# Attention followed by a channel-mixing FFN on eight cores: FFN weights rounded to bf16 in DRAM ahead of time and loaded from there

**Profiler page.** One profiled execution on the slowest core, in us unless ns is written; L12 is line 12 of the kernel. 1 busy time (PEld: TensorE's weight loads), 2 busy tenths in 40 slices (PEclk: granted clock), 3 DMA queues, 4 the chain that ended last, 5 costly groups with the idle time before them and its releaser, 6 DMA issues.

```text
span 771.1 us, 15725 instructions; the slowest of 8 cores (748.7 to 771.1 us)
## 1 busy us (share of the span) xinstructions
PE 617.9 (80%) x4595; PEld 331.8 (43%) x4680; DVE 555.8 (72%) x1140; ACT 539.1 (70%) x1060; POOL 205.9 (27%) x173
## 2 busy tenths in 40 slices
PE   1477778888898899999999998405999898796993
PEld 0233345455555554555555554203554343342441
DVE  3453388989989999888888988329739939949233
ACT  2124288888889988998898888413987495594673
POOL 3450111321331233223312332500103321302214
PEclk9998999999999999999999999856799899898897
DMA  6998186876677587878776686998935073260502
GB/s 147 171 198 141 35 143 114 172 147 132 130 165 140 112 168 135 158 140 156 158 154 126 149 171 107 165 206 92 220 65 190 13 243 103 62 184 34 184 3 109
DMA packets 201826, 104.91 MB, mean 136 GB/s; under 512 B 181008, under 2 KB 184208, under 8 KB 201744
## 3 DMA queue, kind: packets, MB, share of 16 engines
q1 hardware_dynamic: 194128, 89.23, 53.6%
q0 software_dynamic: 7616, 14.68, 11.9%
HBM read 56.70 MB, written 17.30 MB: 96 GB/s over the span
## 4 chain that ended last, share of the span: by engine, by line
PE 41%; DVE 17%; issue 11%; DVEq 9%; DMA 9%; ACT 6%; POOL 3%; SPq 2%; ACTq 1%; POOLq 0%
PE PS L453 17%; PE PS L562 5%; PE PS L472 5%; DMA wbig<-wqkv 5%; PE PS L591 4%; DVE sneg L652 4%; PE PS L603 3%; DVEq L722 3%; DVEq L702 3%; PE PS L493 2%; DMA x2spill<-xb 2%; ACT Pn L811 2%; DVE tmpAB L633 2%; DVE tmpAB L630 2%; SPq L379 2%
## 5 line engine op out<-in xcount | busy, mean ns | idle before, releaser
L811 ACT ACTIVATE Pn<-sneg,nm 128x640 bf16<-128x640 f32 (+1 forms) x272 | 220.9, 814 | 55.1 <-DVE nm L652 41.7
L652 DVE CUSTOM_DVE_ANT_0 sneg<-PS,mqs 128x640 f32<-128x640 f32 (+1 forms) x272 | 216.9, 813 | 53.9 <-PE PS L472 47.7
L453 PE MATMUL PS<-wbig,xll 128*128 128x512 bf16 x741 | 178.1, 381 | 10.1 <-DVE tmpAB L633 8.5
L967 POOL TENSOR_TENSOR kqnat<-tmpAB 128x512 bf16<-128x512 f32 x74 | 94.2, 1274 | 314.4 <-DVE tmpAB L633 309.5
L472 PE MATMUL PS<-kT,qEO 128*128 128x128 bf16 (+3 forms) x641 | 112.5, 278 | 34.6 <-DVE nm L652 33.3
L453 PEld LDWEIGHTS PS<-wbig,xll 128*128 128x128 bf16 x768 | 70.0, 98 | 85.6 <-issue 14.0
L472 PEld LDWEIGHTS PS<-kT,qEO 128*128 128x128 bf16 x656 | 55.1, 99 | 73.2 <-issue 40.3
L493 PE MATMUL PS<-v_nat,PT 128*128 128x64 bf16 x1344 | 63.1, 195 | 9.8 <-DMA PT<-Pn 9.8
L562 PE MATMUL PS<-wout_b,oTs 128*128 128x512 bf16 x253 | 64.7, 394 | 2.9 <-ACT t L902 0.8
L630 DVE TENSOR_TENSOR tmpAB<-PS,sb_tabs 128x512 f32<-128x512 f32 x74 | 50.8, 686 | 19.5 <-PE PS L453 18.4
L493 PEld LDWEIGHTS PS<-v_nat,PT 128*128 128x128 bf16 x1344 | 54.0, 100 | 21.3 <-issue 10.3
(11 more groups left out here) (83 smaller groups left out, 911.4 us busy)
## 6 DMA issues: line engine op xcount, KB each, us to landing
xb<-x_ext SPq DMA_DIRECT2D x20, 512.0 KB, 4.4
x2spill<-xb SPq DMA_DIRECT2D x17, 512.0 KB, 2.9
wbig<-wqkv POOLq DMA_DIRECT2D x12, 512.0 KB, 21.5
kT<-x2spill SPq DMA_DIRECT2D x9, 512.0 KB, 6.8
out<-kT SPq DMA_DIRECT2D x9, 512.0 KB, 4.3
tmpAB<-x2spill SPq DMA_DIRECT2D x8, 512.0 KB, 7.2
v_nat<-x2spill SPq DMA_DIRECT2D x7, 512.0 KB, 8.7
out<-v_nat SPq DMA_DIRECT2D x7, 512.0 KB, 3.1
```

What stands on the lines that cost most here:

```text
L453: last = pe.matmul(PSf[:, col:col + 512], xlt_part(t, c * 128, 128), wslice(base, c, lo, 512), start=(c == 0), stop=(c == 7))
L652: ve.tensor_tensor_reduce(out=sneg[:, dst + lo:dst + 640], in0=PSf[:, col + lo:col + 640], in1=mqs[:, mcol + lo:mcol + 640], scale=-0.125, ...
L811: sc.activation(Pn[:, dst + lo:dst + 640], sneg[:, src + lo:src + 640], AF.Exp, bias=nm[:, hc:hc + 1], scale=-1.0, accum_out=rs[:, hc:hc + ...
L967: gp.tensor_tensor(dst[:, (i % 2) * 512:(i % 2) * 512 + 512], tmpA[:, toff:toff + 512], tmpB[:, toff:toff + 512], ALU.add).then_inc(S["nat ...
```

**Timings so far.**

| what | value |
|---|---|
| time before, median of 3 | 770.66 us (769.71 to 772.07) |
| profiled execution: its time, its span | 772.61 us, 771.1 us |
| the eight cores' spans | 748.7 to 771.1 us |
| PE, DVE, ACT, POOL busy | 617.9, 555.8, 539.1, 205.9 us |
| attention tile in steady state (starts of its projections in the chain, 421.54 to 446.82) | 25.3 us |
| PE waits for `PT<-Pn` from 100 to 460 us | none listed |
| transposing DMA, issue to landing, median from 100 to 460 us | 3.5 us |
| `x2spill<-xb`, issue to landing, median | 2.9 us |
| `xb<-x_ext` (512 KB), issue to landing, median | 4.4 us |
| first load of `wk`, of `wr`, of `wv` on GpSimd | 476.7, 489.0, 492.3 us |
| first FFN product in the chain (L591) | 548.10 us |

**Computes.**

```python
# x: (4, 4096, 1024) f32; 16 heads of 64, causal window of 512
x = x + _layernorm(attn(_layernorm(x), w_qkv, w_out))       # rope on q and k
# FFN, on y = _layernorm(x)
y_prev = y shifted by one token
xr = mu_r * y + (1.0 - mu_r) * y_prev
xk = mu_k * y + (1.0 - mu_k) * y_prev
r = sigmoid(einsum('btc,dc->btd', xr, W_r))
k_act = square(relu(einsum('btc,dc->btd', xk, W_k)))
x = x + _layernorm(r * einsum('btc,dc->btd', k_act, W_v))
```

**Modification.** Over the attention tiles GpSimd issues 24 DMAs, one every 8 slots from slot 78, each of which reads 128 rows of one FFN matrix in f32 and writes them in bf16 to a DRAM buffer `wff`. SyncE, whose queue also carries the transposing DMAs, then loads `wbig` from `wff` in 12 chunks of 512 KB, each matrix in four chunks 6 slots apart. The casting loads on GpSimd are gone. Many slots of the table are set anew by one to a few slots.

```diff
+WF_SLOT = {"wfk": 303, "wfr": 310, "wfv": 320}      # was 298, 314, 317
+WF_STEP = 6
+CAST0 = 78
+CAST_STEP = 8
-STEP_SLOT: xload -17, tabload -20, nb2 49, add2 53
+STEP_SLOT: xload -13, tabload -24, nb2 48, add2 52
-MIX0 = 312
+MIX0 = 315
-MASK_OFF = -3
+MASK_OFF = -1
-HEAD_END = 56
+HEAD_END = 45
-ITEM_SLOT ld -6; OUT_LAG ob 4, store 15, res -3
+ITEM_SLOT ld -5; OUT_LAG ob 3, store 12, res -2
...
     for what, n in WF_SLOT.items():
-        table[(what, n)] = 0
+        for c in range(4):
+            table[(what, n + WF_STEP * c)] = c
+    for i in range(24):
+        table[("cast", CAST0 + CAST_STEP * i)] = i
...
+    d_wff = nc.dram_tensor("wff", [3, D, D], BF16, kind="Internal").ap()
...
# sync_program
+                    for m, (what, last, cast) in enumerate((("wfk", "k1", "castk"), ("wfr", "q1", "castr"),
+                                                            ("wfv", "v1", "castv"))):
+                        c = tile_at(n, what)
+                        if c is not None:
+                            if c == 0:
+                                sync.wait_ge(S[cast], 128)
+                                sync.wait_ge(S["mm"], mm_no(last, NT - 1))
+                            region = (1, 0, 2)[m]
+                            sync.dma_start(
+                                out=wbig.ap().rearrange("p (m c f) -> p m c f", m=3, c=8)[:, region, 2 * c:2 * c + 2, :],
+                                in_=d_wff[m].rearrange("(c p) f -> p c f", p=128)[:, 2 * c:2 * c + 2, :]).then_inc(
+                                S[what], 16)
# gpsimd_program
-                    if tile_at(n, "wfk") is not None:
-                        gp.wait_ge(S["mm"], mm_no("k1", NT - 1))
-                        weight_load(gp, big[:, 1], d_wk.rearrange("(c p) f -> p c f", p=128), "wfk")
-                    ... (the same for wfr and wfv)
+                    i = tile_at(n, "cast")
+                    if i is not None:
+                        m, r = divmod(i, 8)
+                        gp.dma_start(out=d_wff[m, r * 128:(r + 1) * 128, :],
+                                     in_=(d_wk, d_wr, d_wv)[m][r * 128:(r + 1) * 128, :]).then_inc(
+                            S[("castk", "castr", "castv")[m]], 16)
```

More of the change, by code:

```diff
@@ L32 @@
 SEMS = (
-    "setup", "masks", "mask0", "mask1", "consts_on", "pzero", "wk", "wv", "wq", "wo", "wfk", "wfr", "wfv",
+    "setup", "masks", "mask0", "mask1", "consts_on", "pzero", "wk", "wv", "wq", "wo", "castk", "castr", "castv", "wfk", "wfr", "wfv",
     "x0", "x1", "x2r", "x3", "x4", "tab0", "tab1", "tab2", "tab3", "spA", "spB",
@@ L46 @@
            "w0": 44, "w1": 47}
-STEP_SLOT = {"xload": -17, "tabload": -20, "stats1": -8, "rstd1": -7, "norm1": -6, "stats2a": 46,
-             "stats2b": 48, "rstd2": 48, "nb2": 49, "apply2": 52, "add2": 53, "spill": 54}
+STEP_SLOT = {"xload": -13, "tabload": -24, "stats1": -8, "rstd1": -7, "norm1": -6, "stats2a": 46,
+             "stats2b": 48, "rstd2": 48, "nb2": 48, "apply2": 52, "add2": 52, "spill": 54}
 HEAD_SLOT = {
[8 rows of a table removed]
[8 rows of a table added]
 }
@@ L70 @@
           ("fv", 2), ("fv", 3), ("fr", 6), ("fr", 7), ("fv", 4), ("fv", 5), ("fv", 6), ("fv", 7)])
-EARLY_SLOT = {"stats3": 54, "rstd3": 56, "norm3": 58, "tx": 60}
-MASK_OFF = -3
+EARLY_SLOT = {"stats3": 54, "rstd3": 56, "norm3": 57, "tx": 60}
+MASK_OFF = -1
 PREP = 23
 ITEM_STEP = 2
-ITEM_SLOT = {"ld": -6, "stats3": -1, "rstd3": -1, "norm3": 1, "tx": 3}
-MIX0 = 312
+ITEM_SLOT = {"ld": -5, "stats3": -1, "rstd3": -1, "norm3": 1, "tx": 3}
+MIX0 = 315
 MIX0_STEP = 1
 MIX_LEAD = 10
-OUT_LAG = {"ff": 2, "rstd4": 2, "nb4": 3, "t2": 3, "ob": 4, "store": 15, "res": -3}
-WF_SLOT = {"wfk": 298, "wfr": 314, "wfv": 317}
+OUT_LAG = {"ff": 2, "rstd4": 2, "nb4": 3, "t2": 3, "ob": 3, "store": 12, "res": -2}
+WF_SLOT = {"wfk": 303, "wfr": 310, "wfv": 320}
+WF_STEP = 6
+CAST0 = 78
+CAST_STEP = 8
 FULL_SLOT = 332
-HEAD_END = 56
+HEAD_END = 45
 N_FIRST = -30
```

**Outcome.** Change in run time: -3.9%.

The kernel after takes 740.36 us (median of 4 runs, 739.09 to 743.06) against 770.63 us for the kernel before in the same runs: a ratio of 0.961, with a 95% interval of 0.9577 to 0.9643. That is 30 us less. Ratios here leave disturbed executions out, so the times in the experiments are given as the ratio times 770.6 us.

A forecast was written before the change was run, and what follows sets the result against it. The prediction took the DMA engines as the limit at the hand-over from attention to FFN. It summed 770.7 - 26 (earlier FFN) + 3 (rounding ahead) - 2 (clock) = 746 us, range 734 to 762.

The forecast's parts named there:

- What bounds the hand-over: From attention to FFN, DMA engines full with casting loads delay transposes and a spill (18.02 us to land); PE idles 37.5 us.
- So the burst goes, not the work: At the attention-to-FFN passage, twelve plain loads take 30 to 36 us of all DMA engines, against some 37 for casting loads.
- The spacing: Before the FFN, the plain loads are spread over some 35 slots, or 55 us, between transposes needing about half of it.
- The start of the FFN: After attention, VectorE finishes 25 to 30 us sooner, so the FFN starts at 522 us instead of 548.10.
- The cost of the rounding ahead: In the attention tiles, casts add 60 us of all DMA engines over 303 slots, about 480 us; 3 us allowed.
- the DMA share: In the attention tiles, the casts raise it from 0.73 to about 0.86.
- The strongest way to the other side: Casts delay transposes 2 us in each of 15 attention tiles; only 25 of 30 us return: 776 us; slower given 0.06.
- The clock: PE's granted clock, down to 0.50 in the passage to the FFN, falls less, giving 2 us back.

**Why the prediction was right, and where its reasons were not.**

The prediction was 746 us, with a range of 734 to 762; measured were 740.36. The forecast gain was 24.7 us, the measured one 30.3.

**What bounds the hand-over: right.** It said that the DMA engines, full with the rounding loads, hold up the transposes and a spill, and that PE and VectorE stand behind them. In the kernel before, the packets of the rounding loads took 76.8% of the DMA engines' time from 474 to 520 us, 6 transposes were issued, and they landed after 18.7 us in the median; after, 13 were issued and landed after 5.1 us.

**"So the burst goes, not the work": wrong, and this is the main cause of the outcome.** The prediction put the plain loads at 30 to 36 us of all DMA engines, against 37 for the rounding ones, and expected the gain from spreading them out. On the same queue and in the same bursts the plain loads took 21.8 us (10.9% of a 200 us window) and the rounding ones 39.0 (19.5%; 37.2 in the kernel before). With the new slots and the rounding done ahead, but the loads still in bursts on GpSimd's queue, the kernel took 749.6 us against 768.9 with the slots alone: 19.3 of the 30 us. Spreading the rounding loads, without rounding ahead, gave 767.1 us, next to nothing. And loading the rounded weights twice, which is 45.6 us of DMA time without any rounding, gave 769.2 us: all of it lost again. The gain is DMA time taken out of the one stretch where the DMA engines are full, and moved to one where they aren't.

The lower cost goes with the bytes on the wider side of a transfer: a rounding load reads 4 bytes for each 2 that it writes. It isn't the number of packets, though on GpSimd's queue the two look alike: twelve rounding loads have 3072 packets that write 2048 bytes and read 4096, twelve plain ones 1536 of 4096 bytes (both sets have 192 more that hold 4 bytes). On SyncE's queue the same plain loads are again 3072 packets, of 2048 bytes. By the packet records of the traces, a rounding packet of 2048 bytes written took 205 ns in the mean of all in the kernel before, a plain packet of 2048 bytes 105 ns in the kernel after, and one of 4096 bytes 226 ns on GpSimd's queue. So the twelve plain loads took 20.1 us in the kernel after, with as many packets as the rounding ones. Whether a packet's time is the DMA engine's own or its wait for DRAM, no run separates.

The kernel before could have given the price: its plain packets of 4096 bytes took 209 ns, 128 of them make a load of 512 KB, and 128 x 209 / 16 is 1.7 us of all engines, not 2.5 to 3. The Trainium skill ("DMA: Bandwidth & Descriptors", section "SWDGE vs HWDGE vs iDMA") says that a packet holds at best up to 4096 bytes. The weight loads agree, measured by the bytes read; the 24 rounding DMAs from DRAM to DRAM don't, with packets that the profile shows at 16384 bytes (6.03 MB in 368 packets from 100 to 460 us, beside as many of 4 bytes).

**The spacing: a smaller part than was said.** The prediction put the hand-over's gain on it. From 749.6 us, with the rounding ahead and bursts on GpSimd's queue, the rest of the way to 740.4 came from the spacing and from SyncE's queue together: with the spacing alone added it was 744.9, with SyncE's queue alone 746.7. On SyncE's queue the spacing is worth 6 us clear of the noise; the other single steps have intervals that overlap, so how the 9 us divide stays open. The Trainium skill (same page, section "Queues, rings and completion order") says that a DMA engine takes turns between the queues that have work, a packet at a time. In the kernel before the packets of both queues are mixed from 474 to 520 us, 3080 of GpSimd's and 6153 of SyncE's, so they did share the engines, but these counts aren't one for one. With the spaced plain loads on GpSimd's queue the transposes landed after 7.2 us instead of 5.1, yet the FFN's first product came as early as in the kernel after (513.9 and 515.4 us); the chain lost its time at a reload of a spill that took 16.4 us to land, just behind it. No run isolates the turn-taking itself.

**The start of the FFN: right in size, 6.5 us short.** It was put at 522 us instead of 548.10, and came at 515.43. About 4.9 us of that come from an earlier attention, which the prediction left out of its sum although the slots were all set anew. From the last projections to that product the stretch shrank by 27.8 us, against 26 forecast for the FFN's start; with a price of the plain loads that was too high by a half, the closeness of these two is in part luck. With the slots alone this earlier start was mostly lost in the stall (768.9 us, 1.7 us less than before). How much the slots add once the stall is shorter was not tried.

**The cost of the rounding ahead: too high, and the DMA share right by luck.** The prediction gave 3 us for it, from 60 us of all DMA engines over 303 slots, or 480 us. The 23 rounding DMAs from 100 to 460 us took 41 us (11.4% of 360), and all 24 stand between slots 78 and 262, in the trace from 95.1 to 406.1 us. So both the work and the stretch were put too large by about a half, and the share rose from 0.73 to 0.86 as forecast. The transposes landed after 3.9 instead of 3.5 us, and twelve attention tiles took 312.1 us instead of 311.9 (312.0 with the new slots and no rounding ahead). With six slots, 9.5 us, between issue and use, nothing of it reached PE. The strongest way to the other side, 2 us lost in every tile, rested on this and did not happen.

**The clock: right way.** The two 20 us stretches that had 0.50 and 0.67 of 2.4 GHz, that is wholly or mostly the lower level of 1.2 GHz, now show 0.64 and 1.00; PE is busy there for 12.35 and 19.84 us instead of 1.33 and 12.02. Its own share of the gain isn't separated.

**What to carry to other kernels.**

Ask of a stretch with full DMA engines what each transfer costs in engine time, not in bytes written, and take the price from packets that the trace already has: here a load that rounds f32 to bf16 on the way took 1.8 times the time of a plain bf16 load, as it reads twice the bytes. Move that part to a stretch with slack and a latency that the schedule already hides; here, at a DMA share of 0.73, it cost nothing that the tiles show. Spacing the loads by program slots gave next to nothing while they still rounded (768.9 to 767.1 us), since the slots stretch with the stall, and 6 us once the loads were light (746.7 to 740.4 us).

**What the runs showed of the hardware.**

- The DMA engines' time for a weight load went by the bytes on its wider side, not by the number of packets: means, on the slowest core of each profiled execution, of 205 to 220 ns for 4096 bytes read and 2048 written, 226 to 246 ns for 4096 and 4096, 97 to 105 ns for 2048 and 2048. Twelve loads of 512 KB took 37.2 to 43.8 us of all engines when rounding, 21.7 to 23.6 plain on GpSimd's queue, and 18.6 to 20.1 plain on SyncE's.
- The same plain load is cut into packets of 4096 bytes when GpSimd issues it, and of 2048 bytes when SyncE does.
- 24 DMAs that round 128 x 1024 elements from DRAM to DRAM, one every 8 slots, landed in 5.3 to 6.1 us (medians of the three matrices, from 100 to 460 us, beside 112 transposing DMAs), and left the time of an attention tile as it was.
- The cores of a chip differ, and the metric takes the slowest: in the profiled executions their spans ran from 748.7 to 771.1 us before, and from 733.6 to 737.9 after. Part of this is there before the stall (one early projection starts between 129.22 and 134.80 us before, between 124.90 and 129.68 after). Over 16 executions of the kernel before and the 4 of the kernel after, the mean core went from 762.4 to 736.0 us, 26 us, and the slowest core's span from 770.0 to 739.2; some 4 us of the gain are this narrower spread. Why the cores differed so much was not tried.
